# First layer: the state kernel's table made with time on the partitions, other orders, and the reciprocal of the softmax totals one selection round later

### Which function is being tuned?

```python
def _L0_xattn_ref(x_text, x_vision, text_mask, vision_mask, Wq, Wk, Wv, W_film_in, b_film_in, W_film_out, b_film_out, g_norm_in, b_norm_in, g_norm_out, b_norm_out, g_ffn, b_ffn, W1, b1, W2, b2, log_dt, A_re, A_im, C_re, C_im, D_skip, mod_gate):
    import jax, jax.numpy as jnp
    import numpy as np
    B, T, DT, G, DV = (16, 64, 128, 72, 96)
    H, DH = (4, 32)
    INNER = H * DH
    HID = 4 * DT
    N_STATE = 64
    K_TOP = 32

    def layernorm(x, g, b, eps=1e-05):
        m = x.mean(-1, keepdims=True)
        v = x.var(-1, keepdims=True)
        return (x - m) * jax.lax.rsqrt(v + eps) * g + b

    def s4d(x, log_dt, A_re, A_im, C_re, C_im, D_skip):
        Bb, L, D = x.shape
        dt = jnp.exp(log_dt)
        A = A_re + 1j * A_im
        C = C_re + 1j * C_im
        dtA = dt[:, None] * A
        dC = C * (jnp.exp(dtA) - 1.0) / A
        powers = jnp.exp(dtA[:, :, None] * jnp.arange(L))
        K = 2.0 * jnp.einsum('dn,dnl->dl', dC, powers).real
        n = 2 * L
        Kf = jnp.fft.rfft(K, n=n, axis=-1)
        xf = jnp.fft.rfft(x, n=n, axis=1)
        y = jnp.fft.irfft(xf * Kf.T[None], n=n, axis=1)[:, :L]
        return y + x * D_skip
    Bb, Tt, D = x_text.shape
    Gg = x_vision.shape[1]
    Q = (x_text @ Wq).reshape(Bb, Tt, H, DH)
    K = (x_vision @ Wk).reshape(Bb, Gg, H, DH)
    scores = jnp.einsum('bthd,bghd->bhtg', Q, K) / np.sqrt(DH).astype(np.float32)
    scores = jnp.where(vision_mask[:, None, None, :], scores, -jnp.inf)
    topv, topi = jax.lax.top_k(scores, K_TOP)
    probs = jax.nn.softmax(topv, axis=-1)
    bi = jnp.arange(Bb)[:, None, None, None]
    hi = jnp.arange(H)[None, :, None, None]
    ti = jnp.arange(Tt)[None, None, :, None]
    attn = jnp.zeros_like(scores).at[bi, hi, ti, topi].set(probs)
    attn_mean = attn.mean(axis=1)
    V = x_vision @ Wv
    c_t = jnp.einsum('btg,bgd->btd', attn_mean, V)
    c_t = c_t * text_mask[..., None]
    x = layernorm(x_text, g_norm_in, b_norm_in)
    scale_in, shift_in = jnp.split(c_t @ W_film_in + b_film_in, 2, axis=-1)
    x = x * (1.0 + mod_gate * scale_in) + mod_gate * shift_in
    y = s4d(x, log_dt, A_re, A_im, C_re, C_im, D_skip)
    scale_out, shift_out = jnp.split(c_t @ W_film_out + b_film_out, 2, axis=-1)
    y = y * (1.0 + mod_gate * scale_out) + mod_gate * shift_out
    xt = x_text + y
    h = layernorm(xt, g_ffn, b_ffn)
    h = jax.nn.gelu(h @ W1 + b1, approximate=False) @ W2 + b2
    xt = xt + h
    return layernorm(xt, g_norm_out, b_norm_out)
```

### What was edited?

The small matmuls of the table take the fine factor as the stationary side, so that 32 fine times lie on the partitions (`fine` and `coarse` swap places). Each of four groups covers 32 channels and fills a bank of its own; the fourth takes the first one's bank again. ScalarE copies each group with four activations, one for each quarter of the partitions, directly into the turned table `kernT`, one round after its matmuls. The stores to DRAM, the load, VectorE's addition of D_skip and the four transposes go; D_skip is loaded as a row and GpSimd adds it to the table's first row. The spectrum's steps on TensorE and ScalarE come one round earlier (20 to 23) and VectorE's part one round later (22 to 25). VectorE takes the reciprocal of a tile's softmax totals in round 3, not 2. ScalarE makes the deviations at the start of round 20 of a block's schedule instead of late in round 21. GpSimd subtracts the struck-out exponentials ahead of the multiplication that gives the exponentials' shift, and adds the output bias to x in rounds 20 to 23 instead of 4 to 7. VectorE's two copies of keys lie inside its first chain of small steps. Behind the loop TensorE makes the last block's turn after two more matmuls, and the turn of y before the last block's fourth up matmul. The diff, without the list of semaphore names:

```diff
         sem = lambda n: m.semaphore(nc, f"l0_{n}")
-        kernel_dram = nc.dram_tensor("state_kernel", (DIM, COARSE, FINE), FP32, kind="Internal").ap()
-
         mask8, text8 = sb("mask8", [PART, ALLKEYS], U8), sb("text8", [PART, TILES], U8)
...
         bits, guess = two_n[:, 0:J], two_n[:, J:2 * J]
-        rows = angle[0:COARSE].rearrange("p d b -> p (d b)")
         product = ccos[:].rearrange("p d c -> p (d c)").rearrange("p (k f d) -> p k f d", k=4, f=FREQ)
...
         yr_last, yi_last = four(over[:, 0, :]), four(over[:, 1, :])
-        yr, yi, kern, kernT = four(room[:, 0, :]), four(room[:, 1, :]), room[:, 2, :], four(room[:, 3, :])
+        yr, yi, kernT = four(room[:, 0, :]), four(room[:, 1, :]), four(room[:, 3, :])
+        skip = room[0:1, 2, 0:DIM]
         maskf = left
...
         UP = (SCORES, SPILL, XC, XS)
+        KERNEL = (EVEN, ODD, ACC, EVEN)
 
...
                     sp.dma_start(values[CC:CC + 1, 2 * b, :], bias).then_inc(bias_laid, 16)
-                for c in range(4):
-                    sp.wait_ge(kg_kept, 2 * c + 2)
-                    sp.dma_start(kernel_dram[chunk(c)].rearrange("d a b -> a d b"),
-                                 rows[:, c * CHUNK * FINE:(c + 1) * CHUNK * FINE].rearrange("a (d b) -> a d b", b=FINE)).then_inc(k_out, 16)
-                sp.wait_ge(k_out, 64)
-                sp.dma_start(kern, kernel_dram.rearrange("d a b -> d (a b)")).then_inc(kern_in, 16)
+                sp.wait_ge(csin_used, 1)
+                sp.dma_start(skip, a["L0_xattn_D_skip"].rearrange("(o n) -> o n", o=1)).then_inc(skip_in, 16)
                 sp.wait_ge(bias_laid, 64)
-                sp.wait_ge(kern_in, 16)
+                sp.wait_ge(skip_in, 16)
 
...
 
-                def kernel_group(g):
-                    if g == 0:
+                def kernel_group(k):
+                    if k == 0:
                         pe.wait_ge(state_dve, 5)
-                    pe.wait_ge(state_pool, 5 + g // 2 + 1)
-                    if g >= 2:
-                        pe.wait_ge(kg_kept, g - 1)
-                    for at in range(16):
-                        d = g * 16 + at
-                        mm = pe.matmul(ps[0:COARSE, ODD if g % 2 else EVEN, at * FINE:(at + 1) * FINE], coarse[:, d, :], fine[:, d, :],
+                    pe.wait_ge(state_pool, 5 + k + 1)
+                    if k == 3:
+                        pe.wait_ge(kg_kept, 4)
+                    for at in range(CHUNK):
+                        d = k * CHUNK + at
+                        mm = pe.matmul(ps[0:FINE, KERNEL[k], at * COARSE:(at + 1) * COARSE], fine[:, d, :], coarse[:, d, :],
                                        start=True, stop=True)
...
 
-                def turn_kernel():
-                    pe.wait_ge(kern_ready, 1)
-                    for l in range(FREQ):
-                        mm = pe.transpose(ps[:, EVEN, l * PART:(l + 1) * PART], kern[:, l * PART:(l + 1) * PART], m.ident[:])
-                    mm.then_inc(kern_turned, 1)
-
                 def kernel_spectrum(f):
                     if f == 0:
-                        pe.wait_ge(kernT_kept, 1)
+                        pe.wait_ge(kg_kept, 16)
+                        pe.wait_ge(skip_added, 1)
                         pe.wait_ge(tables_in, 48)
...
                     if 13 <= g <= 16:
-                        kernel_group(2 * (g - 13))
-                        kernel_group(2 * (g - 13) + 1)
-                    if g == 20:
-                        turn_kernel()
-                    if 21 <= g <= 24:
-                        kernel_spectrum(g - 21)
+                        kernel_group(g - 13)
+                    if 20 <= g <= 23:
+                        kernel_spectrum(g - 20)
                     b = blocks_at(g, 29)
...
                 up(n + 3)
-                turn_normed(LAST)
                 down(n + 2)
                 down(n + 3)
-                for c in range(4):
+                turn_normed(LAST)
+                for c in range(3):
                     up_last(c)
                 turn_y(LAST - 1)
+                up_last(3)
                 for c in range(4):
...
                     nc.scalar.activation(score[:, i % 2, :], ps[:, 0:2, :].rearrange("p s n -> p (s n)")[:, 0:W], ACT.Copy).then_inc(s_kept, 1)
+
+                def keep_kernel(k):
+                    act.wait_ge(kg_ready, k + 1)
+                    at = ps[0:FINE, KERNEL[k], :].rearrange("b (d l q) -> b q l d", l=FREQ, q=4)
+                    for q in range(4):
+                        nc.scalar.activation(kernT[q * FINE:(q + 1) * FINE, :, chunk(k)], at[:, q], ACT.Copy).then_inc(kg_kept, 1)
 
...
                     i, r = divmod(g, ROUNDS)
+                    b = blocks_at(g, 20)
+                    if b is not None:
+                        if b:
+                            deviation2(b - 1)
+                        deviation1(b)
                     if r == 0:
...
                         ins.then_inc(state_act, 1)
-                    if 13 <= g <= 16:
-                        for n in (2 * (g - 13), 2 * (g - 13) + 1):
-                            act.wait_ge(kg_ready, n + 1)
-                            nc.scalar.activation(rows[:, n * BLOCK:(n + 1) * BLOCK], ps[0:COARSE, ODD if n % 2 else EVEN, :],
-                                                 ACT.Copy).then_inc(kg_kept, 1)
-                    if g == 20:
-                        act.wait_ge(kern_turned, 1)
-                        nc.scalar.activation(kernT, four(ps[:, EVEN, :]), ACT.Copy).then_inc(kernT_kept, 1)
-                    if 21 <= g <= 24:
-                        f = g - 21
+                    if 14 <= g <= 14 + 3:
+                        keep_kernel(g - 14)
+                    if 20 <= g <= 23:
+                        f = g - 20
                         bank = ps[:, (ACC, ODD, EVEN, ACC)[f], 0:2 * DIM]
...
                         nc.scalar.activation(k_side[:, 1, :], bank[:, DIM:], ACT.Copy, scale=turn[:, f, 0:1]).then_inc(side_done, 1)
-                    b = blocks_at(g, 21)
-                    if b is not None:
-                        if b:
-                            deviation2(b - 1)
-                        deviation1(b)
                     b = blocks_at(g, 22)
...
                 dve.tensor_scalar(weight[:], weight[:], 1.0 / H, None, ALU.mult).then_inc(masks_ready, 1)
-                for h in (1, 3):
+                def keep_keys(h):
                     dve.wait_ge(k_ready, h + 1)
...
                 step(dve.tensor_scalar(dt_row, x, EXP_SERIES[0], None, ALU.mult))
-                for factor in EXP_SERIES[1:]:
+                for n, factor in enumerate(EXP_SERIES[1:]):
                     step(dve.scalar_tensor_tensor(dt_row, dt_row, factor, x, ALU.add, ALU.mult))
+                    if n == 2:
+                        keep_keys(1)
                 step(dve.tensor_scalar(dt_row, dt_row, 1.0, None, ALU.add))
                 tt(dt_row, dt_row, two_n[:].bitcast(FP32), ALU.mult)
+                keep_keys(3)
                 dve.wait_ge(params_in, 32)
...
                         one_round(i, r)
-                    if r == 2 and 0 <= i - 1 < TILES:
+                    if r == 3 and 0 <= i - 1 < TILES:
                         invert(i - 1)
...
                         tt(ccos[:], ccos[:], csin[:], ALU.add)
+                        dve.sem_inc(csin_used, 1)
                     if g == 11:
                         dve.tensor_tensor(coarse[:], ccos[:], cmag[:], ALU.mult).then_inc(state_dve, 1)
-                    if g == 19:
-                        dve.wait_ge(kern_in, 16)
-                        dve.tensor_scalar(kern[:, 0:1], kern[:, 0:1], m.col("D_skip"), None, ALU.add).then_inc(kern_ready, 1)
-                    if 21 <= g <= 24:
-                        f = g - 21
+                    if 22 <= g <= 25:
+                        f = g - 22
                         kc = ps[:, (ACC, ODD, EVEN, ACC)[f], 0:DIM]
...
                     if r == 1:
+                        if 0 <= i - 1 < TILES:
+                            leave(i - 1)
                         if i < TILES:
                             lessen(i)
-                        if 0 <= i - 1 < TILES:
-                            leave(i - 1)
                     if r == 2:
...
                         pool.tensor_tensor(g2, g2, den, ALU.mult).then_inc(gains_ready, 1)
-                    if 4 <= g <= 7:
-                        xs = m.x[:, J * (g - 4):J * (g - 3), :]
+                    if 20 <= g <= 23:
+                        xs = m.x[:, J * (g - 20):J * (g - 19), :]
                         pool.wait_ge(gain_scaled, 2)
...
                         pool.tensor_tensor(csin[:], csin[:], across(c2, COARSE), ALU.mult).then_inc(csin_scaled, 1)
+                    if g == 18:
+                        pool.wait_ge(kg_kept, 13)
+                        pool.wait_ge(skip_in, 16)
+                        pool.tensor_tensor(kernT[0:1, 0, :], kernT[0:1, 0, :], skip, ALU.add).then_inc(skip_added, 1)
```

(20 more changed lines are left out.)

### What did one profiled run look like?

One profiled execution on the slowest core, in us unless ns is written; L12 is line 12 of the kernel. 1 busy time (PEld: TensorE's weight loads), 2 busy tenths in 40 slices (PEclk: granted clock), 3 DMA queues, 4 the chain that ended last, 5 costly groups with the idle time before them and its releaser, 6 DMA issues. The chain is left out here.

```text
span 1816.9 us, 26387 instructions
## 1 busy us (share of the span) xinstructions
PE 1642.2 (90%) x8535; PEld 1226.7 (68%) x8535; DVE 1204.6 (66%) x3351; ACT 944.6 (52%) x2281; POOL 485.2 (27%) x456
## 2 busy tenths in 40 slices
PE   5387896799799998899989999998999999989998
PEld 2165563677566665899976666665798899856564
DVE  6978757668366735378757666666778877655553
ACT  3855553555444444465644333223677677655443
POOL 3776561210100000044442000000554555410000
PEclk9698998899999999999999999999999999999999
DMA  3000000000778993000237538460000100021111
GB/s 113 1 13 1 1 1 17 31 1 1 176 146 154 158 156 75 6 2 1 51 122 157 123 72 158 84 170 2 25 1 1 25 1 1 1 93 47 36 42 41
DMA packets 58290, 104.83 MB, mean 58 GB/s; under 512 B 9375, under 2 KB 13447, under 8 KB 58152
## 3 DMA queue, kind: packets, MB, share of 16 engines
q1 hardware_dynamic: 57048, 101.89, 25.6%
q10 hardware_dynamic: 1104, 1.24, 0.3%
HBM read 100.68 MB, written 2.42 MB: 57 GB/s over the span
## 5 line engine op out<-in xcount | busy, mean ns | idle before, releaser
L775 PE MATMUL L_ffn_ps_acc<-L_ffn_hidden,L_ffn_down 128*128 128x512 f32 x640 | 325.8, 593 | 0.9 <-DVE L_ffn_hidden L905 0.5
L1724 POOL TENSOR_TENSOR room<-room,L_xattn_share 128x616 f32<-128x616 f32 x128 | 155.3, 1214 | 135.4 <-DVE L_xattn_share L1665 133.8
L838 ACT ACTIVATE L_ffn_middle<-L_ffn_ps_h 128x512 f32<-128x512 f32 x132 | 77.8, 598 | 165.0 <-PE L_ffn_ps_h L267 159.8
L265 PE MATMUL L_ffn_ps_h<-L_ffn_x_high,L_ffn_up_high 128*128 128x512 f32 x224 | 152.8, 682 | 6.5 <-POOL L_ffn_up_low L703 6.5
L912 DVE TENSOR_TENSOR L_ffn_hidden<-L_ffn_middle,L_ffn_share 128x512 f32<-128x512 f32 x128 | 88.9, 708 | 97.6 <-ACT L_ffn_middle L845 79.5
L896 DVE TENSOR_TENSOR L_ffn_gated<-L_ffn_middle,L_ffn_ps_h 128x512 f32<-128x512 f32 x132 | 90.5, 685 | 94.0 <-PE L_ffn_ps_h L267 53.4
L265 PE MATMUL L_ffn_ps_h<-L_ffn_x_high_odd,L_ffn_up_high 128*128 128x512 f32 x224 | 152.3, 680 | 0.0
L775 PEld LDWEIGHTS L_ffn_ps_acc<-L_ffn_hidden,L_ffn_down 128*128 128x128 f32 x640 | 118.2, 189 | 32.3 <-issue 5.3
L833 ACT ACTIVATE L_ffn_hidden<-L_ffn_middle 128x512 f32<-128x512 f32 x136 | 84.2, 629 | 95.3 <-PE L_ffn_ps_acc L775 49.6
L1657 DVE TENSOR_REDUCE L_xattn_less<-L_xattn_ps_s 128x1 f32<-128x616 f32 x128 | 102.1, 798 | 47.0 <-PE L_xattn_ps_s L267 46.6
L265 PE MATMUL L_xattn_ps_s<-L_xattn_keys_T_high,L_xattn_x_high 128*128 128x308 f32 x384 | 123.6, 322 | 6.8 <-DVE L_xattn_x_low L1651 2.6
(11 more groups left out here) (585 smaller groups left out, 4183.2 us busy)
## 6 DMA issues: line engine op xcount, KB each, us to landing
L_ffn_share<-L_ffn_shares SPq DMA_DIRECT2D x64, 512.0 KB, 11.2
L_ffn_share_rest<-L_ffn_shares SPq DMA_DIRECT2D x64, 512.0 KB, 15.5
L_ffn_share<-L_ffn_shares SPq DMA_DIRECT2D x32, 256.0 KB, 3.8
room<-L_ffn_ups SPq DMA_DIRECT2D x15, 512.0 KB, 5.7
L_ffn_down<-L_ffn_downs SPq DMA_DIRECT2D x6, 512.0 KB, 10.5
L_ffn_down<-L_ffn_downs SPq DMA_DIRECT2D x8, 256.0 KB, 5.5
l_cos<-dft_cos SPq DMA_DIRECT2D x1, 1024.0 KB, 5.8
l_sin<-dft_sin SPq DMA_DIRECT2D x1, 1024.0 KB, 7.8
```

The lines of the kernel that those rows point to most:

```text
L265: pe.matmul(out, w_high, x_high, start=True, stop=False)
L775: pe.matmul(ps_acc[:], down(c), hidden[:, n % HIDDEN, :], start=(c == 0), stop=(c == N - 1 and kind != "gelu")).then_inc(hid_used, 1)
L1724: pool.tensor_tensor(scaled[:, n % 2, :], prob[:, n % 2, :], share[:, n % 4, :].to_broadcast([PART, UNIT]), ALU.mult).then_inc(scaled_read ...
```

### How fast was the old version?

| what | value |
|---|---|
| time, median of 3 runs | 1815.36 us (1815.11 to 1819.25) |
| the profiled execution's own time | 1818.66 us |
| its span | 1816.9 us |
| granted clock of TensorE, mean | 0.959 |
| TensorE busy | 1642.2 us (90%) |
| VectorE busy | 1204.6 us (66%) |
| ScalarE busy | 944.6 us (52%) |
| GpSimd busy | 485.2 us (27%) |

### Faster or slower?

The edit cost 0.58% of the run time.

The changed kernel took 1825.88 us (median of 6 runs, 1823.47 to 1833.27), the kernel before 1816.01 us (median of 6, 1814.06 to 1819.25). The ratio is 1.0058 with a 95% interval of 1.0042 to 1.0075: 9.9 us slower.

The account below looks back on a forecast made before the run. The prediction took VectorE's selection rounds to set the first attention's pace, so its idle time was what could be won: 27 us of waits together, less 7 us taken back, left 20 us, hence 1795 us, range 1786 to 1808.

Parts of the forecast that it names:

- the reciprocal of the softmax totals in selection round 3: First attention: VectorE's reciprocal waits 9.0 us for GpSimd's subtraction; a round later the totals should be there, 8 us won.
- 7 us for all losses together: Taken back from the 27 us for longer waits on y and scaled values, ScalarE's sixteen small copies, GpSimd's bias additions.
- Its account of how the kernel might come out slower, 1820 us: Later reciprocal holds GpSimd in order; VectorE waits about 2 us more in each of 16 tiles, taking 27 us and 5 more.
- the new place of the two copies of keys: VectorE's first copies of keys wait 5.4 us; inside the chain they hide most, with later first scores counted: 3 us won.
- The table without its way through DRAM: First attention: VectorE's addition of D_skip behind the DRAM trip waits 4.9 us and goes, 5 us won.
- The spectrum a round apart: The spectrum's combination on VectorE waits 6.9 us for ScalarE; with TensorE and ScalarE ahead by a round or two, 5.5 us won.
- The roots earlier: VectorE's two reciprocals of deviations wait 4.7 and 2.8 us; with the roots ahead of the exponentials, 4 us won.
- The tail: VectorE's addition behind the turn of y waits 6.3 us; the new order on TensorE gives perhaps 1.5 us.
- The pace: First attention: VectorE sets the pace with selection rounds in program order, busy 20.4 of 25 us in a typical stretch.

### Why was the prediction wrong?

The forecast was 1795 us, 20 us faster; the kernel took 1825.9, 9.9 us slower than before. Two parts of the change cause the loss, and each was shown by undoing it and by making it alone. Times below from kernels with one part changed are given as ratios to the kernel before, measured beside them; the changed kernel's is 1.0058.

**Main cause one: the reciprocal of the softmax totals in selection round 3.** The forecast took 8 us for it, as VectorE waited 9.0 us for the totals and would find them ready a round later. The step that failed is this: it counted the wait at the reciprocal as won and left out, but for a small part, what stands behind the reciprocal. With it put back into round 2 alone, the changed kernel went from a ratio of 1.0058 to 0.9998; moved alone in the kernel before, it made that slower, a ratio of 1.0051. The wait didn't vanish, it moved down the chain: reciprocal, GpSimd's shares and probabilities, TensorE's turn, ScalarE's copy, and, since engines work in program order, all that ScalarE has behind that copy, the next scores among it. One place in the two timelines of VectorE shows the trade (start, duration, engine, line, operation, and in brackets the wait in front of it). Before, around 197 us, it waited for the totals and then for the turned y, that is, y as TensorE has transposed it:

```profile
197.14 0.18 DVE L3181 RECIPROCAL l_inverse<-l_total 128x4 f32<-128x4 f32 x1 [3.50 <-POOL l_total L3426]
199.80 0.69 DVE L3350 TENSOR_TENSOR l_z<-l_z,l_ps 128x512 f32<-128x512 f32 x1 [2.48 <-PE l_ps L2787]
```

In the changed kernel it waited once, for longer than both together:

```profile
209.03 0.69 DVE L3339 TENSOR_TENSOR l_z<-l_z,l_ps 128x512 f32<-128x512 f32 x1 [7.42 <-PE l_ps L2782]
```

In all, the wait for the totals fell from 9.0 to 2.0 us, the wait for the turned y rose from 4.8 to 14.0 us, and 15.4 us of waits for masked scores appeared; with the reciprocal back the three are 10.4, 4.7 and 7.4 us. So the reciprocal accounts for 8.0 of the 15.4 us of masked scores, and not for the rest. The forecast took back 7 us for all losses together: it named the wait for y, which alone grew by 9.2 us, and had nothing in that sum for masked scores. Its account of how the kernel might come out slower, 1820 us, named the right cause, the later reciprocal holding back masks and turned probabilities, but not its form: it put about 2 us in front of each of 16 tiles, and the trace has six waits for masked scores, one of them of 8.6 us. That the time measured lies near this figure is in part luck, as the second cause is not in it.

**Main cause two: VectorE's rounding of the coarse angles was shut out by GpSimd.** The forecast saw in the new place of the two copies of keys a gain of 3 us, and VectorE did reach its first selection round 2.2 us sooner. It did not ask what VectorE would meet. It now issued the rounding 0.06 us after GpSimd began a row of products and a mask without a gap, and the instruction took 10.00 us instead of 1.67: it ended 1.09 us after the last of that row. With GpSimd's second product held behind the rounding, it took 2.92 us and the ratio fell from 1.0058 to 1.0001; with the copies alone put back it took 1.67 us and the ratio was 1.0011; with the copies alone moved in the kernel before it took 11.23 us and the ratio was 1.0039.

**With both causes out** the kernel took 1810.17 us, a ratio of 0.9957: 0.43% or, of 1816 us, some 8 us faster, as against 9.9 us slower. That is what the other parts of the change are worth together.

**The table without its way through DRAM:** 5 us were forecast for VectorE's wait of 4.9 us, and that wait is gone. But tile 5 of the selection, which starts beside it, waits 8.6 us for its masked scores in the changed kernel and still 4.2 us with both causes out, so it seems that little of the gain stayed. Beside that wait TensorE was slower: from 100 to 125 us it was granted 0.62 of full speed in the changed kernel and 0.79 with both causes out, but 0.93 before, and 128 table matmuls in a row took 7.01 us instead of the 4.1 that twice 2.03 us make. The new table isn't needed for such a slow row: with the reciprocal alone moved in the kernel before, 128 matmuls of the old table in a row took 5.22 us. Nor is it enough that TensorE was idle earlier: with the copies alone moved in the kernel before, it was busy for 2.5 and 10.2 us in the two stretches of 25 us from 50 us on, as in the changed kernel (2.5 and 10.4), and was granted 1.00 from 100 to 125 us. No kernel was run that undoes the table alone, so its share is open, and so is what held the clock back.

**The spectrum a round apart:** 5.5 us were forecast of a wait of 6.9 us; 6.1 are left, and 5.6 with both causes out. VectorE's steps still wait for ScalarE, which waits for TensorE (1.4 us in front of its copy at 136.02 us).

**The roots earlier:** 4 us were forecast; the waits of 4.7 and 2.8 us both went, 7.5 us. With the reciprocal back in round 2, 1.1 us returned. Right in kind, and too small.

**The tail:** 1.5 us were forecast; the addition behind the turn of y waits 5.6 instead of 6.3 us, 0.7 us.

**The pace:** the forecast had VectorE set it in the first attention. From 100 to 125 us TensorE was the busiest already in the kernel before (21.3 of 25 us, VectorE 15.2), and 23.5 against 15.4 us in the changed one; the longest wait for masked scores lies behind that stretch. What VectorE lost in the first attention the later layers kept: the changed kernel was 6.6 us behind at the last selection round and 6.8 us at 577 us. At that same instruction the profiled execution was 1.7 us behind the kernel before with GpSimd's second product held, 1.4 us ahead with the reciprocal back, and 5.8 us ahead with both; moved alone in the kernel before, the reciprocal put it 12.4 us behind and the copies 6.7 us. So both losses, and the gain of the rest, arise before 577 us. The remainder of the 9.9 us between the medians was not located; every other profiled execution lost 1.3 to 3.6 us between 577 and 760 us, where no part of the change is.

### What carries over to other kernels?

A wait that is moved to a later place in an in-order schedule is won only if nothing downstream is due before it: follow the result of the waiting instruction through every engine, and to what stands behind it in their queues, before counting the idle time as saved. Where VectorE and GpSimd both work on large tiles, look at which of their instructions will overlap after a shift, even one of 2 us; a duration that differs for one instruction between two kernels is a loss that the list of waits doesn't show. And take a change of many parts apart: here two of its parts hid the gain of the others.

### What did the runs show of the hardware?

- One VectorE instruction (one input, 128x2048 fp32) can be shut out by a row of GpSimd instructions without a gap for the whole row, not just for one of them: 10.00, 10.01 and 11.23 us in three kernels, each time ending 1.08 or 1.09 us after GpSimd's last instruction.
- Who gets in is not settled by the start alone. With 0.06 or 0.07 us between GpSimd's start and VectorE's it took 10.00 us in the changed kernel and 2.92 us in the two in which a wait stands in GpSimd's queue behind its next instruction; issued 1.3 us into GpSimd's instruction it got in at the end of that one and took 1.67 us, in three kernels. What decides it stays open.
- Instructions with two inputs were blocked too, for shorter: 4.03 instead of 2.29 us at the same place. The Trainium skill, "VectorE: DVE Perf Modes", section "Mode 2×_2P — use both read ports for one tensor", says that an fp32 operation with one tensor input can use both read ports and run twice as fast, and one with two can't. The traces agree: 2048 elements with one input were done 1.08 or 1.09 us after GpSimd had ended, and with two inputs they took 2.29 us unblocked.
